# Causal and window mask as a product behind the exponential, on GpSimd and VectorE, instead of mask matmuls on TensorE

**Profiler page.** One profiled execution on the slowest core, in us unless ns is written; L12 is line 12 of the kernel. 1 busy time (PEld: TensorE's weight loads), 2 busy tenths in 40 slices (PEclk: granted clock), 3 DMA queues, 4 the chain that ended last, 5 costly groups with the idle time before them and its releaser, 6 DMA issues.

```text
span 341.1 us, 7984 instructions
## 1 busy us (share of the span) xinstructions
PE 291.4 (85%) x3329; PEld 150.4 (44%) x3329; DVE 216.5 (63%) x450; ACT 154.2 (45%) x288; POOL 119.4 (35%) x107
## 2 busy tenths in 40 slices
PE   8994829089989998987999997989899997997595
PEld 2452416045454544535364445453435554434413
DVE  1285195828876655999283969696829736247734
ACT  1023323155564346546474646264847525533150
POOL 4631062546533263362222259422222800003300
PEclk9997678789999799999999999999999999999769
DMA  7400000110000020000000000000000000000000
GB/s 276 141 4 3 0 0 2 38 38 3 3 2 2 0 79 3 2 2 2 3 2 0 2 2 2 3 0 17 3 2 2 2 2 11 9 0 2 0 15 15
DMA packets 3523, 5.92 MB, mean 17 GB/s; under 512 B 2577, under 2 KB 2593, under 8 KB 3489
## 3 DMA queue, kind: packets, MB, share of 16 engines
q0 software_dynamic: 768, 2.62, 2.7%
q1 hardware_dynamic: 2576, 1.85, 1.6%
q10 hardware_dynamic: 144, 0.95, 0.7%
HBM read 4.90 MB, written 0.52 MB: 16 GB/s over the span
## 4 chain that ended last, share of the span: by engine, by line
PE 52%; DVE 16%; issue 5%; POOL 4%; ACT 3%; ACTq 0%; DVEq 0%; POOLq 0%
PE O L1124 11%; PE SS L1093 6%; PE O L1135 5%; PE M L1146 4%; DVE nw L788 4%; PE SS L1101 2%; PE Q L1039 2%; PE M L1185 2%; DVE t L751 2%; PE Q L1172 2%; PE Q L1067 2%; DVE o L793 1%; PE M L1153 1%; POOL qr L322 1%; ACT pT L537 1%
## 5 line engine op out<-in xcount | busy, mean ns | idle before, releaser
L537 ACT ACTIVATE pT<-SS,shift 128x768 f32<-128x768 f32 x64 | 57.6, 900 | 41.6 <-PE SS L1117 41.4
L322 POOL TENSOR_TENSOR qr<-t 128x1024 f32<-128x1024 f32 x15 | 35.4, 2358 | 57.3 <-DVE t L754 57.2
L1093 PE MATMUL SS<-qT,kT 64*64 64x256 f32 x512 | 46.3, 418 | 9.3 <-ACT pT L537 9.1
L329 POOL TENSOR_TENSOR qs<-qr,qstat 128x1024 f32<-128x1024 f32 x14 | 26.8, 1911 | 67.8 <-DVE qstat L687 67.8
L799 DVE TENSOR_TENSOR h<-h,M 128x64 f32<-128x64 f32 x15 | 3.3, 221 | 51.5 <-PE M L1153 46.3
L1124 PE MATMUL O<-pT,vw 128*32 128x512 f32 x240 | 32.6, 614 | 0.0
L788 DVE SCALAR_TENSOR_TENSOR nw<-nw,r 128x512 f32<-128x512 f32 x16 | 31.1, 1946 | 0.6
L751 DVE TENSOR_TENSOR t<-Q,early 128x1024 f32<-128x1024 f32 x16 | 19.5, 1221 | 18.7 <-PE Q L1039 18.7
L1135 PE MATMUL O<-pT,vw 64*32 64x256 f32 x480 | 29.0, 388 | 0.0
L1093 PEld LDWEIGHTS SS<-qT,kT 64*64 64x64 f32 x512 | 14.9, 137 | 30.3 <-issue 23.6
L1101 PE MATMUL SS<-qT,kT 64*64 64x128 f32 x512 | 27.9, 279 | 0.0
(11 more groups left out here) (223 smaller groups left out, 527.1 us busy)
## 6 DMA issues: line engine op xcount, KB each, us to landing
early<-in_early ACTq DMA_DIRECT2D x1, 932.0 KB, 5.4
late<-in_late SPq DMA_DIRECT2D x1, 718.0 KB, 6.7
proj<-in_proj SPq DMA_DIRECT2D x1, 546.0 KB, 5.3
out_h<-h SPq DMA_DIRECT2D x4, 128.0 KB, 2.0
emb<-in_table,idx POOLq DMA_INDIRECT x16, 2.9
emb<-in_table SPq DMA_DIRECT2D x4, 5.0 KB
idx<-in_tok SPq DMA_DIRECT2D x1, 8.0 KB, 3.7
```

What stands on the lines that cost most here:

```text
L322: pool.tensor_tensor(qr[u % 2][:, :, :], t1[u % 2][:, :, :], t2[u % 2][:, :, :], ALU.add).then_inc(s_qr, 1)
L329: pool.tensor_tensor(qs[u % 2][:, :, :], qr[u % 2][:, :, :], qstat[u % 2][:, 4, :].unsqueeze(2).broadcast_to([P, H, D]), ALU.mult).then_in ...
L537: act.activation(pT[u % 2][:, k].rearrange("p r j c -> p r (j c)"), SS[:, :, 0:J * KEYS], ACT.Exp, bias=shift[:, 1:2]).then_inc(s_p, 1)
L1093: pe.matmul(both[cols, r, :, 0:P], keys[rows, at:at + D], qt[rows, 2 * k:2 * k + 2, :], start=True, stop=False, skip_group_check=True)
```

**Starting point.**

| what | value |
|---|---|
| median of 3 runs | 343.39 us (342.6 to 344.12) |
| the profiled execution's own time | 342.99 us |
| span in its trace | 341.1 us |
| PE (TensorE) busy | 291.4 us (85%) |
| DVE (VectorE) busy | 216.5 us (63%) |
| ACT (ScalarE) busy | 154.2 us (45%) |
| POOL (GpSimd) busy | 119.4 us (35%) |
| mask matmuls, L1117, 256 of them | 20.8 us busy, 284 ns mean |
| the Newton step of the divide, L788, VectorE, 16 of them | 31.1 us busy, 1946 ns mean |

**Reference program.**

```python
mask = (cols <= rows) & (rows - cols <= WINDOW)      # WINDOW = 128
scores = jnp.einsum('bqgtd,bqgsd->bqgts', q, k) * scale
scores = jnp.where(mask[None, None, None], scores, NEG)   # NEG = -1e30
attn = jax.nn.softmax(scores, axis=-1)
out = jnp.einsum('bqgts,bqgsd->bqgtd', attn, v)
```

**Patch.** The four mask matmuls per group of scores, the bf16 table `far` and the matrix `unit_m` are gone. `early` instead holds `seen`, a table of zeros and ones for the first tile of a sequence and for the others. Behind the exponential `pT` is multiplied in place by it: groups 0 to 2 of a tile on GpSimd (`keep_seen`), group 3 on VectorE (`keep_last_seen`). TensorE's weighing waits for these products instead of the exponentials.

```diff
-        far = sb("far", [P, 6 * D], BF16)
-        unit_m = sb("unit_m", [P, D], BF16)
...
+            def keep_seen(u, k):
+
+                pool.wait_ge(s_p, UNITS * u + k + 1)
+                mask = ec("seen").rearrange("p (n c) -> p n c", c=KEYS)[:, min(u % TILES, 1), :]
+                at = pT[u % 2][:, k].rearrange("p r j c -> p (r j) c")
+                pool.tensor_tensor(at, at, mask.unsqueeze(1).broadcast_to([P, 2 * J, KEYS]), ALU.mult).then_inc(s_seen, 1)
+
             gather(0)
             pool.wait_ge(s_early, 16)
-            pool.tensor_copy(far[:, :], ec("far")).then_inc(s_far, 1)
-            pool.tensor_copy(unit_m[:, :], ec("ident2")).then_inc(s_far, 1)
             gather(1)
             turn_first_keys()
             add_turned(0)
+            for k in range(UNITS - 1):
+                keep_seen(0, k)
             turn_keys(0)
...
                 if u + 2 < U:
                     scale_q(u + 2)
+                if u:
+                    keep_seen(u, 0)
                 if s == 0 and b + 2 < B:
                     gather(b + 2)
                 elif s == 1 and b >= 2:
                     base_steps(b - 2)
                 elif s == 2 and b + 1 < B:
                     scale_keys(b + 1)
+                if u:
+                    keep_seen(u, 1)
                 if u + 3 < U:
                     add_turned(u + 3)
+                if u:
+                    keep_seen(u, 2)
...
+            def keep_last_seen(u):
+
+                k = UNITS - 1
+                dve.wait_ge(s_p, UNITS * u + k + 1)
+                mask = ec("seen").rearrange("p (n c) -> p n c", c=KEYS)[:, min(u % TILES, 1), :]
+                at = pT[u % 2][:, k].rearrange("p r j c -> p (r j) c")
+                dve.tensor_tensor(at, at, mask.unsqueeze(1).broadcast_to([P, 2 * J, KEYS]), ALU.mult).then_inc(s_seen3, 1)
...
                 if s == 3 and b >= 1:
                     gate_max(b - 1)
+                if u:
+                    keep_last_seen(u - 1)
                 if u + 2 < U:
                     query_sums(u + 2)
...
             norm_scale("FX", f, t)
+            keep_last_seen(U - 1)
             add_y(U - 2)
...
-                        pe.matmul(both[cols, r, :, P:KEYS], keys[rows, at:at + D],
-                                  qt[rows, 2 * k:2 * k + 2, seen], start=False, stop=False, skip_group_check=True)
-                for half in range(2):
-                    cols = slice(D * half, D * half + D)
-                    for r in range(2):
-                        rows = slice(D * r, D * r + D)
-                        blocks = far[rows, :].rearrange("p (n c) -> p n c", c=D)
-                        if half == 0 and t == 0:
-                            dst, src = both[cols, r, :, :], far[rows, 0:3 * D].unsqueeze(1).broadcast_to([D, J, 3 * D])
-                        elif half == 0:
-                            dst = both[cols, r, :, D:KEYS]
-                            src = far[rows, 3 * D:5 * D].unsqueeze(1).broadcast_to([D, J, 2 * D])
-                        else:
-                            at = 4 if t == 0 else 2
-                            dst = both[cols, r].rearrange("p j (n c) -> p j n c", c=D)[:, :, 0::2, :]
-                            src = blocks[:, at:at + 2, :].unsqueeze(1).broadcast_to([D, J, 2, D])
-                        last = pe.matmul(dst, unit_m[rows, :], src, start=False, stop=True, skip_group_check=True)
+                        last = pe.matmul(both[cols, r, :, P:KEYS], keys[rows, at:at + D],
+                                         qt[rows, 2 * k:2 * k + 2, seen], start=False, stop=True,
+                                         skip_group_check=True)
                 last.then_inc(s_sc, 1)
...
-            pe.wait_ge(s_far, 2)
...
-                    pe.wait_ge(s_p, UNITS * u)
+                    pe.wait_ge(s_seen, 3 * u)
+                    pe.wait_ge(s_seen3, u)
...
-            pe.wait_ge(s_p, UNITS * U)
+            pe.wait_ge(s_seen, 3 * U)
+            pe.wait_ge(s_seen3, U)
             weigh_own(n, DN)
...
+    none, all_ = np.zeros((D, D), f32), np.ones((D, D), f32)
+    seen = np.block([[none, none, above, all_, below, above], [above, all_, none, above, all_, below]])
```

More of the change, by code:

```diff
@@ L24 @@
 LN_EPS, RMS_EPS = 1e-5, 1.1920929e-07
-FAR = -32768.0
 def _columns(parts):
@@ L37 @@
                            ("sin", TILES * D), ("kcos", TILES * D), ("ksin", TILES * D), ("qn", D), ("kn", D),
-                           ("far", 6 * D)])
+                           ("seen", 2 * KEYS)])
 LATE, LATE_W = _columns([("wo", PAIRS * D), ("eW2", E * EH2), ("sW3", D), ("eW3", 2 * P), ("eb1", E),
@@ L207, in build @@
         s_ones = sem("s_ones")
-        s_far = sem("s_far")
+        s_seen = sem("s_seen")
+        s_seen3 = sem("s_seen3")
         s_shift = sem("s_shift")
@@ L1385, in _tables @@
     at = np.arange(D)
[L1386 to L1389, removed]
+    above = (at[:, None] <= at[None, :]).astype(f32)
+    below = (at[:, None] >= at[None, :]).astype(f32)
+    none, all_ = np.zeros((D, D), f32), np.ones((D, D), f32)
+    seen = np.block([[none, none, above, all_, below, above], [above, all_, none, above, all_, below]])
     e = np.arange(E)
@@ L1393, in _tables @@
         "kcos": by_tile(np.roll(cos, D, 0)), "ksin": by_tile(np.roll(sin, D, 0)),
-        "ident2": np.tile(np.eye(D, dtype=f32), (2, 1)), "far": np.tile(far, (2, 1)),
+        "ident2": np.tile(np.eye(D, dtype=f32), (2, 1)), "seen": seen,
         "before": np.tile((e[None, :] < e[:, None]).astype(f32).reshape(1, E * E), (P, 1)),
@@ L1415 @@
     early = _pack(EARLY, EARLY_W, P, {**{k: t[k] for k in ("wide", "corner", "ident2", "cos", "sin", "kcos", "ksin",
-                                                           "far")},
+                                                           "seen")},
                                       "qn": rows(i["attn_q_norm_w"]), "kn": rows(i["attn_k_norm_w"])})
```

**Forecast.** TensorE was taken to bound the kernel from about 60 to 300 us; 12 us gained less 3, 3.5 and 2 left about 3.5 us gained, so 339.8 us was predicted, range 333 to 347.

**After the run.** The edit cost 11.5% of the run time.

The changed kernel takes 381.06 us against 343.00 us before: a ratio of 1.1152 (95% interval 1.1097 to 1.1208), 38 us slower. The profiled execution has a span of 378.3 us, against 341.1. Medians in this document are of all runs of a kernel and ratios of its fast runs alone; where a kernel had a run in the slower state, the median of its fast ones is at most 0.7 us lower.

What follows compares the result with a forecast made beforehand.

Steps and rivals of the forecast that it cites:

- mostly the products wait in slack: Middle tiles: a tile's weighing comes a third of a tile after its last exponential, so most products delay nothing.
- two places: No slack at ScalarE's wait for GpSimd's sum in tile 9 (3 us) and at the last weighing (3.5 us).
- 2 us besides: VectorE holds back while GpSimd runs, as in the divide's Newton step: 2 us added.
- The mask's term: TensorE without mask matmuls: 0.22 us back per group, 64 groups, 14 us, counted as 12 us gained.
- The price of a product: GpSimd's product of 768 columns, scaled from 1.91 us for 1024: about 1.4 us, 4.3 us per tile.
- charged 3.5 us, at its last use: At the end, the last weighing waits for VectorE's product behind the norm, until about 303.1 instead of 299.59: 3.5 us.
- ScalarE's wait for GpSimd's sum of the queries: Tile 9: two products ahead of GpSimd's sum add 3 us to 1.81 us; TensorE feels 2 to 3.
- The strongest rival in the prediction: VectorE's SBUF instructions stall behind GpSimd's products, about 1 us per tile, 16 us in all, ending near 350 us; no chance given.

**Why the prediction was wrong.**

**The main cause.** The products stand in the fixed orders of GpSimd and VectorE, whose later steps the next tiles need, and their presence there makes TensorE stand and then run at a lower clock. With the mask matmuls out and no products the kernel took 338.6 us. With GpSimd's products alone it took 364.9 us (26.3 more), with VectorE's alone 353.4 us (14.7 more), and the two excesses make up 41.0 of the 42.4 us that the whole change costs above it. With GpSimd's products alone it made no difference whether TensorE waited for them: 364.3 us when nobody did. With all products in place and nobody waiting the kernel took 372.1 us, so only 9 of the 42 us went with the waits for them.

**The step that failed: "mostly the products wait in slack".** The prediction asked when the product's own reader, the weighing, needs it, saw a third of a tile of slack, and charged only two places and 2 us besides. That slack was there: in the middle tiles of the kernel before, 3.2 to 8.2 us lie between a tile's last exponential and its weighing. What the prediction left out is what the products do to the other steps of GpSimd and VectorE, also when nobody waits for the products. On GpSimd one such step is the sum of the queries three tiles ahead; ScalarE squares that sum in a fixed order and cannot go on to its copies and exponentials before. Fills of the same length, which read nothing and which nobody waits for, cost 16 us when two of each three stood ahead of that sum (355.0 us) and 7 us when the same fills stood behind it (345.5 us).

The place ahead of the sum is a part of GpSimd's 26 us and not the larger one. In the trace of the changed kernel ten of the 15 sums begin within 0.1 us of the end of VectorE's turning, as in the first two lines; two in the start are late in the kernel before too; three stood behind a product, for 4.4 us in all, as in the last three lines:

```profile
111.34 0.68 DVE L765 TENSOR_TENSOR t<-Q,early 128x512 f32<-128x512 f32 x1
112.11 2.36 POOL L320 TENSOR_TENSOR qr<-t 128x1024 f32<-128x1024 f32 x1 [1.43 <-DVE t L765]
...
223.95 0.68 DVE L765 TENSOR_TENSOR t<-Q,early 128x512 f32<-128x512 f32 x1
224.72 1.81 POOL L369 TENSOR_TENSOR pT<-pT,early 128x768 f32<-128x768 f32 x1
226.49 2.81 POOL L320 TENSOR_TENSOR qr<-t 128x1024 f32<-128x1024 f32 x1
```

How the rest of the 26 us comes about was not separated, except that real products cost about 9 us more than fills.

**The mask's term was mis-sized.** The prediction took the step from the mask's start to the next work, 0.22 us, times 64 groups, 14 us, of which it counted 12. But without the mask the last part of the scores takes 0.33 us to the next work, where scores and mask together took 0.44: the mask cost 0.11 us per group in a middle tile and 0.15 in the first tile of a sequence (0.48 to 0.33), 7.7 us in all (48 x 0.11 + 16 x 0.15). With the mask matmuls out and nothing in their place the kernel gained 4.9 us (interval 2.5 to 7.3 by the ratio); in its trace TensorE is idle 3.2 us longer. Even with free products the change could not have given 12 us.

**The price of a product was read from the wrong row.** It was scaled from a product of 1024 columns that spreads one value over each 64 columns (1.91 us) to 1.4 us. The sum of two full operands, 2.36 us for 1024 columns, would have given 1.77. Undisturbed products took 1.81 us and the mean was 1.95, 93 us in all, for 48 products.

**VectorE's product was charged 3.5 us, at its last use, and cost 14.7.** Alone it takes 1.00 us in the mean, 16 us in all, and TensorE waits 11.4 us for it, 3.6 of them at the end and 7.8 in the middle, where the prediction saw slack. There it stands behind the divide in VectorE's order; that this place makes it late is read from the trace. The 2 us for VectorE held back beside GpSimd were too few as well: with GpSimd's products alone VectorE's other work between first and last weighing took 13 us longer when TensorE waited for them, 18 when it did not (170.8 and 175.7 us after 157.8). Beside GpSimd's products the mean of VectorE's own product is 1.52 us. The worst case in the trace of the changed kernel:

```profile
130.54 1.82 POOL L369 TENSOR_TENSOR pT<-pT,early 128x768 f32<-128x768 f32 x1
131.68 5.55 DVE L802 TENSOR_TENSOR pT<-pT,early 128x768 f32<-128x768 f32 x1
132.31 2.34 POOL L320 TENSOR_TENSOR qr<-t 128x1024 f32<-128x1024 f32 x1
134.61 1.80 POOL L369 TENSOR_TENSOR pT<-pT,early 128x768 f32<-128x768 f32 x1
137.49 1.93 PE L1132 MATMUL O<-pT,ones 128*32 128x512 f32 x8 [5.74 <-DVE pT L802]
```

VectorE's product starts beside one of GpSimd's instructions and ends only at 137.23, 0.8 us after the third in a row has ended; TensorE waits 5.74 us for it. The Trainium skill, "SBUF — State Buffer", section "Who interferes with whom", says that a VectorE instruction with two inputs in SBUF contends with a GpSimd instruction that reads SBUF; its section "Summary: rules for kernel authors" adds that the second one to issue blocks until the first finishes. The trace agrees on the blocking, and goes beyond it: it lasted over three instructions, not one. In time this seems the smaller part of GpSimd's cost, if it is what sets products apart from fills that read nothing: about 9 of 26 us.

**The clock was not in the sum at all.** The granted clock fell to the lower of its two levels after long waits. Windows view of the changed kernel, before the wait shown above, during it and in two stretches after it: length, then busy time of TensorE, its weight loads, VectorE, ScalarE and GpSimd, and the granted clock.

```profile
125.00:131.00 6.00, 4.94 (x84) 2.91 (x84) 5.83 (x11) 2.92 (x4) 4.92 (x6) 1.00 0.29 82
131.00:137.00 6.00, 0.75 (x16) 0.38 (x14) 6.00 (x2) 2.31 (x4) 5.41 (x3) 0.86 0.11 29
137.00:143.00 6.00, 5.51 (x40) 2.38 (x44) 2.06 (x6) 1.70 (x5) 3.23 (x2) 0.57 0.01 3
143.00:146.00 3.00, 3.00 (x46) 1.11 (x38) 0.49 (x2) 0.90 (x1) 2.22 (x2) 1.00 0.00 0
```

TensorE is busy for 0.75 of 6 us; then the clock is 0.57 over the next 6 us, mostly at 1.2 GHz, and eight weighing matmuls take 1.93 us in place of 1.07. Between the first and the last weighing the time at the lower level grew from some 5 to some 42 us, by the mean granted clock of 0.99 and 0.92. Half of the 37 us more, some 19 us, is an estimate of what that cost. The kernel without mask and products, which has the same matmuls, gives a little less: TensorE is busy 205.6 us there and 220.6 us in the changed kernel, 15 us more, and idle 20.4 and 44.9 us, 24.5 more. No run kept the clock up by itself, so the split is read from the trace and not shown by a run. That it is no effect of TensorE having less to do is shown: with the mask out and no products the clock was 0.98.

**What held, and what held by luck.** The last weighing waits 3.78 us for VectorE's product (3.5 forecast). In the tile in which GpSimd also does sums for the experts, ScalarE's wait for GpSimd's sum of the queries grew from 1.81 to 6.01 us, 4.2 us more (3 forecast); the product ahead of the sum accounts for 1.8 of them, and 2 come from VectorE's later turning. TensorE lost 2 us more in waits there (2 to 3 forecast), but not by the path forecast: its wait for ScalarE's copy behind the square was 1.64 us before and 1.61 after, and what grew is its wait for VectorE's turning of the queries, from 0.38 to 2.41 us. The strongest rival in the prediction, that VectorE stalls beside GpSimd's products by 16 us in all and the kernel ends near 350 us, named the right side and a stall that came about (13 to 18 us on VectorE). It left out the products' places in both queues, and the clock.

**What to carry to other kernels.**

Before work is moved to an engine that looks idle, ask what stands behind it in that engine's order and who waits for that, and which engine it holds up beside it, not only who reads the moved work: here the same fills cost 16 us when they stood ahead of a step that others wait for, and 7 us behind it. What an overlapped group of matmuls costs is the step from the instruction before it to the one after it, with the group and without: of the 0.22 us that the mask's own step showed, 0.11 us were still needed when the mask was gone. A new long wait on TensorE has two prices, itself and the work at the lower clock behind it. How the waiting is cut matters: the two kernels with fills had TensorE idle for the same 27 us in the middle, with waits of up to 4.05 and up to 2.58 us, and its busy time differed by 7.7 us, at a clock of 0.94 and 0.99.

**What the runs showed of the hardware that I had not expected.**

- A VectorE product of two SBUF operands, 0.95 us alone, took 5.55 us beside three GpSimd instructions in a row: it did not get its turn between them.
- It goes the other way too: GpSimd's products that began behind its sum while VectorE worked took 2.27 us instead of 1.81.
- Fills on GpSimd, which read nothing, hold VectorE up too. With the fills behind the sum VectorE's short scalar step on 16 columns took 593 ns in the mean, 207 before, and VectorE's busy time in the middle was 172.8 us against 156.75 with the fills ahead of the sum.
- A single wait of TensorE of 5.7 us was followed by some 6 us at a mean granted clock of 0.57.
